# Second pair's query products and rotation issued inside the first step of the second attention, and the second batch stacked one late unit sooner

### Which function is being tuned?

```python
# layer 0: cross-attention, then 16 routed experts (top 2) and 2 shared experts
x = x + _L0_xattn_ref(_layernorm(x), mask, ctx, ctx, wq, wk, wv, wo)
x = x + _L0_ffn_ref(_layernorm(x), ...)
# layer 1: 16 query heads of width 8, 4 key heads, over channels; T = 256
q = jnp.einsum('oc,bct->bot', Wq, query) + bq[None, :, None]
q = q.reshape(B, Hq, d, T).transpose(0, 1, 3, 2)
q = q * cos + _rotate_half(q) * sin
scores = jnp.einsum('bhqd,bhkd->bhqk', q, k) * scale
attn = jax.nn.softmax(scores, axis=-1)
out = jnp.einsum('bhqk,bhkd->bhqd', attn, v)
...
x = x + _L1_ffn_ref(_layernorm(x), W_up, W_gate, W_down)
```

### What was edited?

Three edits in the order of the list. `q1`, `q1r` and `q1s` of the batches 2 and 3 leave the last two expert units. They are placed in step 0 of the attention: the product of batch 2 behind the first `max`, its rotation and the product of batch 3 behind the second, the rotation of batch 3 behind the third. `q1a` of batch 1, the six DMAs that ScalarE issues, moves from behind unit 39's `hidden` and `split` to ahead of them. The work itself is the same.

```diff
     among[LATE + 1] = [("wsum", 2), ("quant", 2, 0), ("combine", 0), ("combine", 1), ("rows2", 0)]
-    among[LATE + 2] = [("q1", 0), ("q1", 1), ("q1r", 0), ("q1s", 0), ("q1r", 1)]
-    among[LATE + 3] = [("q1a", 1), ("combine", 2), ("combine", 3), ("rows2", 1), ("gather", 2), ("gather", 3)]
-    among[LATE + 4] = [("q1", 2), ("q1", 3), ("q1r", 2), ("q1r", 3)]
+    among[LATE + 2] = [("q1", 0), ("q1", 1), ("q1r", 0), ("q1s", 0), ("q1r", 1), ("q1a", 1)]
+    among[LATE + 3] = [("combine", 2), ("combine", 3), ("rows2", 1), ("gather", 2), ("gather", 3)]
...
         p += among.get(i, [])
-    p += [("q1s", 2), ("q1s", 3)]
     return p
...
     side = [[], [], [], []]
+    if s == 0:
+        side[0] += [("q1", 2)]
+        side[1] += [("q1r", 2), ("q1s", 2), ("q1", 3)]
+        side[2] += [("q1r", 3), ("q1s", 3)]
     if g == 0 and o in (6, 7):
```

### What does the profiler show before the change?

One profiled execution on the slowest core, in us unless ns is written; L12 is line 12 of the kernel. 1 busy time (PEld: TensorE's weight loads), 2 busy tenths in 40 slices (PEclk: granted clock), 3 DMA queues, 4 the chain that ended last, 5 costly groups with the idle time before them and its releaser, 6 DMA issues. The chain is left out here.

```text
span 716.7 us, 11855 instructions
## 1 busy us (share of the span) xinstructions
PE 544.4 (76%) x4251; PEld 318.6 (44%) x4251; DVE 469.9 (66%) x1072; ACT 324.1 (45%) x486; POOL 266.3 (37%) x330
## 2 busy tenths in 40 slices
PE   2499999886978767775286868787777888776987
PEld 1277677764657556642032223334232343222454
DVE  2388495675657848576978788866877666860442
ACT  1021744434426555510036435654664558747532
POOL 3002758766600000226546244563544330110523
PEclk9889999996889989855569569999999999979999
DMA  8971511154335686623507202551026210101100
GB/s 255 300 209 30 188 60 48 63 117 135 121 82 127 154 189 160 183 59 82 68 12 137 64 18 38 117 113 47 3 53 120 36 48 2 35 7 32 33 30 29
DMA packets 92796, 64.60 MB, mean 90 GB/s; under 512 B 44081, under 2 KB 86723, under 8 KB 91779
## 3 DMA queue, kind: packets, MB, share of 16 engines
q1 hardware_dynamic: 87827, 54.78, 31.8%
q0 software_dynamic: 4096, 8.69, 4.3%
q10 hardware_dynamic: 816, 0.39, 0.3%
HBM read 31.00 MB, written 20.19 MB: 71 GB/s over the span
## 5 line engine op out<-in xcount | busy, mean ns | idle before, releaser
L1900 DVE TENSOR_REDUCE M<-ps 128x2 f32<-128x512 f32 x256 | 163.8, 683 | 46.4 <-PE ps L1142 45.5
L1081 ACT ACTIVATE RW<-ps 128x1024 f32<-128x1024 f32 x128 | 128.4, 1026 | 137.0 <-PE ps L1142 136.6
L1142 PE MATMUL ps<-RS 128*128 128x128 f16 (+3 forms) x912 | 91.6, 259 | 28.5 <-issue 13.9
L1142 PEld LDWEIGHTS ps<-RS 128*128 128x128 f16 (+1 forms) x912 | 77.7, 125 | 42.4 <-issue 24.7
L1142 PE MATMUL ps<-RW,Vs 128*32 128x256 f32 x1024 | 76.6, 422 | 8.0 <-ACT wqkvo L1101 6.7
L1142 PE MATMUL ps<-RS,RW 48*128 48x256 bf16 (+1 forms) x448 | 59.3, 311 | 25.8 <-DVE M L1900 18.7
L917 POOL DMA_INDIRECT RW<-expert_scratch,pos x32 | 31.1, 970 | 113.3 <-DMA expert_scratch<-RS 104.1
L1142 PE MATMUL ps<-tmp,xrow 48*128 48x256 bf16 x256 | 29.9, 316 | 37.2 <-DVE M L1900 30.2
L1142 PEld LDWEIGHTS ps<-RS,RW 48*128 48x128 bf16 (+1 forms) x448 | 31.6, 106 | 54.6 <-DVE M L1900 26.0
L959 POOL TENSOR_TENSOR RS<-RS,RW 128x512 f16<-128x512 f32 x32 | 36.6, 1155 | 47.3 <-ACT RW L1127 47.2
L1142 PE MATMUL ps<-RW,RS 50*128 50x512 bf16 (+1 forms) x224 | 43.2, 370 | 8.4 <-DVE RS L1737 2.5
(11 more groups left out here) (244 smaller groups left out, 965.8 us busy)
## 6 DMA issues: line engine op xcount, KB each, us to landing
expert_scratch<-RS SPq DMA_DIRECT2D x24, 256.0 KB, 2.8
RW<-in_wg SPq DMA_DIRECT2D x6, 384.0 KB, 6.1
RW<-in_wu SPq DMA_DIRECT2D x6, 384.0 KB, 6.0
RW<-in_w SPq DMA_DIRECT2D x3, 768.0 KB, 7.3
q_scratch<-RS SPq DMA_DIRECT2D x12, 192.0 KB, 5.0
acc<-in_x SPq DMA_DIRECT2D x4, 512.0 KB, 7.9
RS<-in_ctxT SPq DMA_DIRECT2D x8, 256.0 KB, 4.6
RS<-in_ctx SPq DMA_DIRECT2D x4, 512.0 KB, 5.6
```

Of the source, the lines that this page charges most:

```text
L1081: act.activation(PT[:, k, :, :].rearrange("p i k -> p (i k)"), tile("st", n, 2), ACT.Exp, scale=float(HD) ** -0.5)\
L1142: return pe.matmul(out, lhsT, rhs, start=first, stop=last)
L1900: dve.tensor_reduce(M[:, 2 * p + kv // 2, at:at + 2], tile("smax", 2 * n + i).rearrange("p (a b) -> p a b", a=2), AX.X, ALU.max).then_inc( ...
```

### What were the times without the change?

| | |
|---|---|
| time, median of 3 runs | 720.54 us (712.87 to 726.66) |
| profiled execution | 718.5 us, span 716.7 us |
| TensorE, VectorE, ScalarE, GpSimd busy | 76%, 66%, 45%, 37% |
| granted clock over the span, 318 to 334 us, 334 to 349 us | 0.885, 0.50, 0.50 |
| busy from 318 to 334 us: TensorE, VectorE, ScalarE | 10.98, 8.14, 2.36 us |
| busy from 334 to 349 us: TensorE, VectorE, ScalarE | 5.44, 13.48, 0.00 us |
| four score matmuls of one `max` piece at clock 0.50 | 0.61 us |
| maxima, 256 reductions on VectorE | 163.8 us, 683 ns each |

### Did it help?

Run time went up by 1.5%.

The changed kernel took 727.67 us (median of 6) against 717.48 us for the kernel before (6 runs): a ratio of 1.0146, 95% interval 1.0098 to 1.0194. In a second comparison on one chip the ratio was 1.0113 (1.0069 to 1.0157). It is slower, by 8 to 10 us. The ratios, and the means further down, leave out executions more than 1.5% above the fastest of their kernel, the slow ones. The forecast of 722.5 us had the sign, and 727.67 us lies in its range of 715 to 729; the price was several times the 2 us that it gave. The forecast also started from 720.54 us, the median of three runs, and the kernel before has now 717.48: this 3 us too high a base hides part of the error in the price. The profiled execution took 727.74 us, span 726.0 us, mean granted clock 0.873 (before 0.885).

A forecast was written before the change was run, and what follows sets the result against it. VectorE and TensorE waiting for each other, then VectorE's maxima, were taken to bound the kernel. Against 3.3 us won stood 5.7 us given back, about 2.4 us later, taken as 2 us: 722.5 us, range 715 to 729.

The forecast's parts named there:

- the sign: Whole kernel: slower than before, by 2 us, at 722.5 us; 0.95 chance of staying within 2%.
- Step 1: Ahead of the attention: without VectorE's wait behind four products, the first maxima begin at about 332.0 instead of 335.3, 3.3 us won.
- Step 2: Last expert unit: ScalarE's six issues, 4.63 us, come ahead of unit 39's activation, so VectorE's work for it slips 3.1 us.
- Step 3: Attention's first step: two rotations (1.8 us of VectorE) and waits in the three-bank ring give back 5.7 us.
- Step 4: Later attention: second pair's stacking ends some 3 us later, ahead of its use; of about 2.4 us delay, 2 us stays.
- The faster rival: Attention's first step: at granted clock 1.0 products and scores take half, about 716 us; over 2% faster given chance 0.02.
- The slower rival: Attention: the shift brings longer stretches at granted clock 0.50, about 736 us; over 2% slower given chance 0.03.

### Why the prediction had the sign and not the size

**The main cause of the loss.** The change makes one run of work on VectorE longer, from the end of batch 1's split into bf16 terms to the ninth reduction (the start of the attention's fifth `max` piece): 24.4 us in three traces of the changed kernel, against 22.6, 19.9, 18.5 and 18.8 us in four of the kernel before, mean 19.95. That is about 4.5 us: 5.4 us more inside the attention's first step, where the two moved rotations take VectorE's time and the moved products hold banks that the scores wait for, and 0.9 us less ahead of it. The mean times are 716.8 us (50 executions of before) and 724.3 us (10 changed), 7.5 us apart. About 2.5 us more go with the clock: the changed kernel's executions had a mean granted clock of 0.879 and before's 0.886, and over 97 executions of six kernels the time fell by 3.3 us for each 0.01 of clock. At equal clock the fit leaves 5.1 us, standard error 0.8, for the change; over all 114 executions whose clock is on record it leaves 4.1 us. Such a fit shows that lower clock and longer time go together, not which brings the other.

**Step 1, what would be won: wrong in its base.** The forecast was that the maxima start 3.3 us sooner, since VectorE no longer waits for four products and the unit behind them. In the first pair of traces that was so to 0.1 us (335.3 to 331.9 us, counted from the split 16.7 to 13.4). But it took the kernel before as it ran in one execution, with its late units at granted clock 0.5. That trace also held the longest of the four starts, so the agreement was luck. From split to first maximum the kernel before took 16.7 us in that trace and 14.7, 12.7 and 13.0 us in three others. The changed kernel took 13.4 us each time. So the gain averages 0.9 us, and in two of four traces it is a loss. This is the term that was mis-sized. The forecast also had no term for the landing of the stacked rows. With the products moved and ScalarE's issues left at their old place, TensorE stood idle for 5.00 us and VectorE for 1.80 us, and the maxima began 12.1 us after the split, because the last row landed only after 11.4 us.

**Step 2, ScalarE's early issues: right in the slip.** The forecast had six issues of 4.63 us in all ahead of the last unit's activation, and a slip of 3.1 us. (The 4.63 us is ScalarE's idle time in the kernel before; the six issues themselves span 4.95 us there.) The trace has 4.65 us of issues, 5.49 us of idle VectorE and the unit at 323.99 instead of 320.93 us. With this move alone the kernel took 722.4 us against 717.9, a ratio of 1.0067 (1.0034 to 1.0100), by itself 2.4 to 7.2 us. It also explains why the changed kernel took 13.4 us each time: a wait for TensorE, which is shorter when the clock is high, is replaced by a wait for an issuing engine. The twelve matmuls that lead the last unit took 2.74 us in one trace of the changed kernel (granted clock 0.5) and 1.48 us in another (1.0), and the start was at 13.4 us in both. What the move was to buy, the second batch's rows stacked sooner, did not come: the last of them landed 11.5 to 11.7 us after the split, against 11.3 to 12.5 us in the kernel before. The Trainium skill, "Perfetto Trace Analysis", section "What 'DMA-bound' means", says that the window on an issuing engine's track is the generation of descriptors and not the movement of data; the trace agrees: the window of the six issues ends at 323.19 us and ScalarE's activation follows at 323.29, while the last transfer lands at 330.02.

**Step 3, what is given back in the attention's first step: right, to 0.3 us on average.** The forecast was 5.7 us for two rotations on VectorE (1.8 us) and three waits in the ring of three banks. From the first to the ninth reduction the kernel took 11.0 to 11.1 us instead of 5.2 to 5.8, so 5.2 to 5.9 us more. Of this the two rotations are 1.7 us, and three waits of VectorE grew from 0.17 us each to 0.77, 2.70 and 0.70 us. With the product tiles in another ring of banks, free in that step, and the order unchanged, it took 7.5 us, and the whole kernel 720.1 us against 716.1, a ratio of 1.0029 (0.9998 to 1.0061) in place of 1.0113 and 1.0146. So 3.5 us of the price are bank waits: the scores that had banks free stood in TensorE's queue behind a product that had none. The Trainium skill, "TensorE: Matmul & The Clock Gate", section "Step-by-step: what each phase is for", states that matmuls stay in program order; the trace agrees, with TensorE idle for 2.14 us ahead of the product of batch 3 and the third scores right behind it.

**Step 4, "the rest may absorb it": not seen.** The stacking of the second pair ended 3 us later and was not waited for, as forecast. With three reductions added in that step and nothing moved, 1.9 us of work, the kernel took 2.1 us more (ratio 1.0029, 0.9993 to 1.0064). From the ninth reduction to the last one the kernel before took 294.7 to 306.3 us and the changed one 296.8 to 300.1 us, so the traces show neither time given back nor a later loss, and would not show one of 2 us.

**The faster rival** (clock 1.0 in the new step) had the wrong side: a higher clock shortens the waits of the kernel before, which sit ahead of the attention (16.7 us from split to first reduction where all of it ran at 0.5, 12.7 us in the fastest trace). In none of the three traces of the changed kernel was the new step at clock 1.0; all of it ran at 0.5. The slower rival (longer stretches at 0.5 in the attention, 736 us) fits in kind at most: the mean clock was 0.879 against 0.886.

**A theory that fell** after the result: that only 1.9 us are local and that a shift of 2 us brings the longer half-clock stretches by itself. The three added reductions brought 2.1 us, at most 4.6, and not 8, and a second trace of the changed kernel was back to 78.0 us in the last stage, from 83.0 us, and to a span of 716.6 us.

**What stays open** is why the changed kernel's granted clock was lower on average, 0.879 against 0.886. In the last stage, for one, its three traces spent 24.9, 6.8 and 5.4 us at 0.5, the four of before 0.6 to 5.3 us. Ten executions do not tell whether this follows from the change. An unaltered copy of the kernel before came out at 1.0016 (0.9973 to 1.0058), so parts of 0.2% are not resolved here.

### What carries over to other kernels?

Price a wait for TensorE from several executions, not one: where the clock is at its lower level in the trace at hand, the gain from taking that wait away can be overstated, here 3.3 us for 0.9. Read when a transfer lands, and not when it is issued: six issues moved 3 us ahead landed no sooner, and held up ScalarE's own work. Before work moves into a step that runs from a small ring of banks, count who holds each bank and who stands behind it in the queue: two products and rotations that cost about 2 us ahead of the step (12.1 us to the first reduction without them, 14.3 us on average with them) cost 5 us in it, and 3.5 us of that went away with another ring. An engine that issues transfers is busy for as long as its compute pieces then wait, here 4.65 us for six.

### What did the runs show of the hardware?

The same code took 22.6 us in a stretch where all of it was at granted clock 0.5 (1.2 GHz) and 18.5 us where 12 us of it were. The executions of the kernel before spread from 708.7 to 732.3 us. In the kernel with only the products moved, the first scores came 5.00 us after TensorE was free, 4.1 us after the last stacking transfer of 64 KB had been issued and 0.09 us after it had landed. Six such transfers issued by ScalarE took 8.3 to 8.4 us from the first issue to the last landing in three traces where SyncE's six had all but finished, and 11.5 to 13.4 us in eight where they had not.
